# The first latent projection (fc1) computed in quads of seven products instead of plain groups

### What is the reference?

```python
x = x + layernorm(attn_ref(layernorm(x), Wqkv, bqkv, Wo, bo))      # 4 x 2048 tokens of 4096
h = layernorm(x)                                                   # "hid" below
logits = h @ gate_w                                                # 8 experts
s = sum of the two largest logits of a token
shared = (relu(h @ up_w) ** 2) @ down_w                            # 4096 -> 8192 -> 4096
latent = h @ fc1_w                                                 # 4096 -> 2048
moe = (latent @ expert_w) * s                                      # 2048 -> 2048
x = x + layernorm(shared + moe @ fc2_w)
```

### What does the change do?

Two of the 16 latent chunks stay plain and come first; the other 14 are computed by 7 quads of seven products, with 4 PSUM banks. The quads of fc1 and of both halves of up share one numbering (0 to 6, 7 to 22, 23 to 38) and one function. In all of them the products run in the order M5, M2, M1, M6, M7, M3, M4 (it was M3, M5, M1, M6, M2, M7, M4), and ScalarE copies three banks of a quad (M5, M2, M1) where it copied four. The router's matmuls follow the two plain chunks. The sums of `hid` are made at the head of fc1. The roles of the eight weight units, the order of the ring's slots and some addresses are new: `moe` and the second half of `hb` start at 144 KB. Of `hid_sums`, `block_sum` and `combine` the new text is shown; `wait_block` and `first_left` only wait.

```diff
+RING = (192, 176, 184, 200)
+T_EX, T_F, T_DA, T_DB, T_END = 2, 10, 26, 58, 82
 D_A, D_B, D_C = 64, 128, 192
 W_A, W_B = 8, 32
-SLOT_A = (2, 0, 1)
-SLOT_B = (1, 2, 0, 3)
-M3, M5, M1, M6, M2, M7, M4 = range(1, 8)
-COPIED = (M3, M5, M1, M2)
...
+F_EX = 4
+Q_UP = (7, 23)
+N_QUAD = 39
+M5, M2, M1, M6, M7, M3, M4 = range(1, 8)
 NST = 6
+SLOT_UNITS = ((4, 5), (0, 1), (2, 3), (6, 7))
+
+FIRST_UNITS = {
+    0: {"A11": 0, "A12": 1, "A21": 2, "A22": 3, "SA5": 6, "SA2": 7, "SA1": 4, "SPARE": 5},
+    Q_UP[0]: {"A11": 6, "A12": 7, "A21": 4, "A22": 5, "SA5": 2, "SA2": 3, "SA1": 0, "SPARE": 1},
+    Q_UP[1]: {"A11": 0, "A12": 1, "A21": 4, "A22": 5, "SA5": 2, "SA2": 3, "SA1": 7, "SPARE": 6},
+}
+TAKES_OVER = {"A11": "SPARE", "A12": "SA5", "A21": "SA2", "A22": "SA1",
+              "SA5": "A21", "SA2": "A12", "SA1": "A11", "SPARE": "A22"}
+FREED = {"SPARE": 0, "SA5": M5, "SA2": M2, "SA1": M1, "A21": M6, "A12": M7, "A11": M3, "A22": M4}
+LOADED = ("A11", "A12", "A21", "A22")
...
+def slot_freed(qn, slot):
+    role_of = {u: r for r, u in UNIT[qn].items()}
+    return max(FREED[role_of[u]] for u in SLOT_UNITS[slot])
+
+
+def slots_by_age(qn, slots):
+    return sorted(slots, key=lambda sl: slot_freed(qn, sl))
+
+
+SLOT_EX = slots_by_age(Q_UP[0] - 1, (0, 1, 2, 3))
+SLOT_A = slots_by_age(Q_UP[1] - 1, (0, 1, 2))
+SLOT_B = slots_by_age(N_QUAD - 1, (0, 1, 2, 3))
...
+            elif qn == Q_UP[1]:
+                if role == "A11":
+                    g.wait_ge(wt_used, W_A + 23)
+                elif role == "A21":
+                    g.wait_ge(wt_used, W_A + 24)
...
+                g.wait_ge(u_mm, 7 * (qn - 2) + M4)
             else:
...
+                g.wait_ge(u_mm, 7 * (qn - 1) + {"A12": M5, "A21": M2, "A22": M1}[role])
+            W = Wf1[2 + 2 * qn + i] if qn < Q_UP[0] else Wup[2 * (qn - Q_UP[0]) + i]
+            src = W[:, 16 * j:16 * j + 16].rearrange("p a b -> p (a b)")
...
+        def gate(h):
+            for tc in range(4 * h, 4 * h + 4):
+                for c in range(32):
+                    mm = t.matmul(psp[:, 4, 8 * tc:8 * tc + 8], hid[tc // 4][:, c, tokens(tc)],
+                                  gw[:, c], start=(c == 0), stop=(c == 31))
+            if h == 1:
+                mm.then_inc(g_mm, 1)
...
+        def bank_free(qn, k):
+            m = k + 1
+            if m in (M5, M2, M1):
+                t.wait_ge(u_cp, 3 * qn + m)
+            elif m in (M6, M7):
+                t.wait_ge(u_67, 2 * qn + m - M6 + 1)
+            elif qn < Q_UP[0]:
+                t.wait_ge(c_out, 4 * qn + (2 if m == M3 else 4))
+            else:
+                t.wait_ge(u_34, 2 * (qn - Q_UP[0]) + m - M3 + 1)
+
+        def product(q0, banks, before_bank, qn, m, w, x):
+            n = 7 * (qn - q0) + m - 1
+            if n < banks:
+                before_bank(n)
+            else:
+                bank_free(q0 + (n - banks) // 7, (n - banks) % 7)
+            for c in range(16):
+                mm = t.matmul(psp[:, n % banks], w[:, 128 * c:128 * c + 128], x[:, c],
+                              start=(c == 0), stop=(c == 15))
+            mm.then_inc(u_mm, 1)
+
...
+        def quad(q0, banks, before_bank, qn):
+            def hid_ready(n):
+                if qn == 0:
+                    t.wait_ge(hx_rdy, n)
+
+            t.wait_ge(ws_rdy, 5 * qn + 1)
+            product(q0, banks, before_bank, qn, M5, unit(qn, "SA5"), hid[1][:, 16:32])
+            t.wait_ge(ws_rdy, 5 * qn + 2)
+            product(q0, banks, before_bank, qn, M2, unit(qn, "SA2"), hid[0][:, 0:16])
+            t.wait_ge(ws_rdy, 5 * qn + 3)
+            hid_ready(8)
+            product(q0, banks, before_bank, qn, M1, unit(qn, "SA1"), x1)
+            t.wait_ge(ws_rdy, 5 * qn + 4)
+            product(q0, banks, before_bank, qn, M6, unit(qn, "A21"), x6)
+            t.wait_ge(ws_rdy, 5 * qn + 5)
+            hid_ready(12)
+            product(q0, banks, before_bank, qn, M7, unit(qn, "A12"), x7)
+            wait_block(qn, "A11")
+            hid_ready(16)
+            product(q0, banks, before_bank, qn, M3, unit(qn, "A11"), hid[1][:, 0:16])
+            wait_block(qn, "A22")
+            hid_ready(20)
+            product(q0, banks, before_bank, qn, M4, unit(qn, "A22"), hid[0][:, 16:32])
...
         t.wait_ge(ht_ev, 16)
-        fc1(0, 0)
-        fc1(1, 0)
+        fc1_first(0, 0)
+        fc1_first(1, 0)
         hid_t(7)
         t.wait_ge(ht_ev, 32)
-        fc1(0, 1)
-        fc1(1, 1)
-        for lc in range(2, 16):
-            fc1(lc, 0)
-            fc1(lc, 1)
-            if lc == 7:
...
-            if lc == 11:
+        fc1_first(0, 1)
+        fc1_first(1, 1)
+        t.wait_ge(s_gw, 16)
+        gate(0)
+        gate(1)
+
+        def first_left(bank):
+            t.wait_ge(lat_ev, bank + 1)
+
+        for qn in range(Q_UP[0]):
+            quad(0, 4, first_left, qn)
+            if qn == 3:
                 t.wait_ge(g_top, 1)
                 for tc in range(8):
                     mm = t.matmul(psp[:, 5 + tc // 4, tokens(tc)],
                                   scol[:, tc:tc + 1].broadcast_to([128, 128]), idf[:],
                                   start=True, stop=True)
                 mm.then_inc(sr_mm, 1)
+
         for mc in range(16):
             n = T_EX + mc // 2
             wait_tile(n)
             for h in range(2):
-                f = F_EX + 2 * mc + h
...
+                e = 2 * mc + h
+                bank = (e + 1) % 4
+                if e < 4:
+                    bank_free(Q_UP[0] - 1, 3 + e)
                 else:
...
+                    t.wait_ge(moe_ev, e - 3)
+                if e == 0:
+                    t.wait_ge(lat_ev, 4)
+                    t.wait_ge(c_out, 4 * Q_UP[0] - 4)
+                for c in range(16):
+                    if e == 0 and c == 14:
+                        t.wait_ge(c_out, 4 * Q_UP[0])
+                    mm = t.matmul(psp[:, bank], wf[ring_slot(n)][:, 2048 * (mc % 2) + 128 * c:2048 * (mc % 2) + 128 * c + 128],
+                                  lat[:, c, 512 * h:512 * h + 512], start=(c == 0), stop=(c == 15))
+                mm.then_inc(f_mm, 1)
...
+        def hid_sums(k):
+            for p in range(4):
+                c = slice(4 * p, 4 * p + 4)
+                if k == 0:
+                    ins = v.tensor_add(x6[:, c], b11[:, c], b12[:, c])
+                elif k == 1:
+                    ins = v.tensor_add(x1[:, c], b11[:, c], b22[:, c])
+                elif k == 2:
+                    ins = v.tensor_add(x7[:, c], b21[:, c], b22[:, c])
+                elif k == 3:
+                    ins = v.tensor_sub(b12[:, c], b12[:, c], b22[:, c])
+                else:
+                    ins = v.tensor_sub(b21[:, c], b21[:, c], b11[:, c])
+                ins.then_inc(hx_rdy, 1)
...
+        def block_sum(qn, k):
+            first = qn == 0 or qn in Q_UP
             if k == 0:
...
+                for role in ("A11", "A12"):
+                    v.wait_ge(wo_un_ld[UNIT[qn][role]], UNIT_LD[qn][role])
+                if not first:
                     v.wait_ge(u_mm, 7 * (qn - 1) + M6)
...
+                elif qn == Q_UP[0]:
                     v.wait_ge(wt_used, 8)
...
+                elif qn == Q_UP[1]:
                     v.wait_ge(dn_mm, D_A + 64)
                 ins = v.tensor_add(unit(qn, "SA5")[:], unit(qn, "A11")[:], unit(qn, "A12")[:])
...
+        def combine(qn, banks, more):
+            q0 = max(q for q in (0,) + Q_UP if q <= qn)
+            p5, p2, p1, pe_ = (temps(qn)[k][:] for k in range(4))
+            h1, h2 = slice(0, 512), slice(512, 1024)
+
+            def bank(m):
+                return psp[:, (7 * (qn - q0) + m - 1) % banks]
+
+            def output(i, cols, src):
+                c = 2 * (qn - q0) + i
+                dst = hb[c // 16][:, c % 16, cols]
+                v.scalar_tensor_tensor(dst, src, 0.0, src, ALU.max, ALU.mult).then_inc(c_out, 1)
+
+            if qn > 0:
+                v.wait_ge(c_out, 4 * qn)
+            v.wait_ge(u_cp, 3 * qn + 3)
+            v.tensor_sub(pe_, p1, p2)
+            v.drain()
+            v.tensor_sub(p1, p1, p5)
+            v.drain()
+            v.wait_ge(u_mm, 7 * qn + M6)
+            v.tensor_add(pe_, pe_, bank(M6)).then_inc(u_67, 1)
+            if more:
+                block_sum(qn + 1, 0)
+            v.wait_ge(u_mm, 7 * qn + M7)
+            v.tensor_add(p1, p1, bank(M7)).then_inc(u_67, 1)
+            if more:
+                block_sum(qn + 1, 1)
+            v.drain()
+            v.wait_ge(u_mm, 7 * qn + M3)
+            if qn < Q_UP[0]:
+                l0 = 2 + 2 * qn
+                v.tensor_add(lat[:, l0, h2], p5, bank(M3)).then_inc(c_out, 1)
+                v.tensor_add(lat[:, l0 + 1, h2], pe_, bank(M3)).then_inc(c_out, 1)
+            else:
+                v.tensor_add(p5, p5, bank(M3))
+                v.tensor_add(pe_, pe_, bank(M3)).then_inc(u_34, 1)
                 v.drain()
+                output(0, h2, p5)
+                output(1, h2, pe_)
+            if more:
```

(206 more changed lines are left out.)

229 lines of the change are left out of this document (44 added, 185 removed).

### What does the profiler show before the change?

One profiled execution on the slowest core, in us unless ns is written; L12 is line 12 of the kernel. 1 busy time (PEld: TensorE's weight loads), 2 busy tenths in 40 slices (PEclk: granted clock), 3 DMA queues, 4 the chain that ended last, 5 costly groups with the idle time before them and its releaser, 6 DMA issues.

```text
span 3175.7 us, 38556 instructions; the slowest of 8 cores (3159.4 to 3175.7 us)
## 1 busy us (share of the span) xinstructions
PE 3079.3 (97%) x15672; PEld 1503.3 (47%) x15672; DVE 1045.2 (33%) x1477; ACT 521.3 (16%) x773; POOL 273.6 (9%) x437
## 2 busy tenths in 40 slices
PE   6899999999999999999999999999999999999995
PEld 2378446854444444444444444444444444444442
DVE  3597100042830022002556520000055565111187
ACT  2223100122740000111000101010111000000066
POOL 1000000000000000000000002121110000222000
PEclk9999999999999999999999999999999999999998
DMA  9784653412693334775545547666665546999899
GB/s 158 121 136 67 106 97 64 81 27 106 226 229 64 67 59 75 159 158 119 95 81 85 92 77 127 112 111 115 109 108 92 91 80 108 174 160 162 175 232 209
DMA packets 80525, 373.96 MB, mean 118 GB/s; under 512 B 9312, under 2 KB 9696, under 8 KB 53216
## 3 DMA queue, kind: packets, MB, share of 16 engines
q0 software_dynamic: 62352, 289.50, 54.7%
q1 hardware_dynamic: 18000, 82.00, 7.9%
HBM read 530.92 MB, written 83.89 MB: 194 GB/s over the span
## 4 chain that ended last, share of the span: by engine, by line
PE 89%; DMA 6%; DVE 2%; issue 1%; ACT 0%; POOL 0%; DVEq 0%; SPq 0%; ACTq 0%; POOLq 0%
PE psp L819 29%; PE psp L788 24%; PE psp L722 10%; PE psp L537 9%; PE psp L546 7%; PE psp L879 3%; DMA out<-xs 2%; PE psp L650 2%; PE psp L671 2%; DMA wf<-WdB 1%; PE psp L698 1%; DMA xc<-xb 1%; PE psp L593 1%; DMA out<-pt 1%; DMA pt<-out 1%
## 5 line engine op out<-in xcount | busy, mean ns | idle before, releaser
L819 PE MATMUL psp<-wf,hb 128*128 128x512 bf16 x3456 | 748.2, 380 | 6.0 <-DMA wf<-WdB 6.0
L819 PEld LDWEIGHTS psp<-wf,hb 128*128 128x128 bf16 x3456 | 338.5, 98 | 415.3 <-issue 8.8
L788 PE MATMUL psp<-hid,un 128*128 128x512 bf16 x2048 | 452.8, 379 | 0.0
L788 PE MATMUL psp<-x,un 128*128 128x512 bf16 x1536 | 342.0, 379 | 0.0
L788 PEld LDWEIGHTS psp<-hid,un 128*128 128x128 bf16 x2048 | 200.4, 98 | 241.6
L1126 DVE TENSOR_TENSOR un<-un,un 128x2048 bf16<-128x2048 bf16 x32 | 39.2, 1225 | 786.8 <-PE psp L819 645.8
L788 PEld LDWEIGHTS psp<-x,un 128*128 128x128 bf16 x1536 | 150.3, 98 | 181.2
L722 PE MATMUL psp<-hid,wf 128*128 128x512 bf16 x1024 | 225.8, 384 | 1.2 <-DVE hid L1030 1.2
L819 PE MATMUL psp<-wf,moe 128*128 128x512 bf16 x1024 | 221.2, 379 | 0.0
L537 PE MATMUL psp<-xc,w 128*128 128x512 bf16 x896 | 198.2, 383 | 8.2 <-DVE xc L898 8.2
L1437 ACT ACTIVATE tp<-psp 128x512 f32<-128x512 f32 x128 | 76.2, 597 | 683.0 <-PE psp L788 673.9
(11 more groups left out here) (171 smaller groups left out, 2442.9 us busy)
## 6 DMA issues: line engine op xcount, KB each, us to landing
un<-Wup POOLq DMA_DIRECT2D x128, 512.0 KB, 5.6
wf<-Wf POOLq DMA_DIRECT2D x32, 1024.0 KB, 9.2
wf<-WdA POOLq DMA_DIRECT2D x32, 1024.0 KB, 8.7
xc<-xb POOLq DMA_DIRECT2D x16, 1024.0 KB, 50.9
xs<-xn SPq DMA_DIRECT2D x8, 2048.0 KB, 10.3
out<-xs SPq DMA_DIRECT2D x8, 2048.0 KB, 15.7
pa_d<-stf SPq DMA_DIRECT2D x64, 256.0 KB, 5.8
pa_d<-sta POOLq DMA_DIRECT2D x64, 256.0 KB, 9.2
```

Of the source, the lines that this page charges most:

```text
L788: mm = t.matmul(psp[:, n % 8], w[:, 128 * c:128 * c + 128], x[:, c], start=(c == 0), stop=(c == 15))
L819: mm = t.matmul(psp[:, tc], src[:, c, 128 * tc:128 * tc + 128], w[:, 512 * k:512 * k + 512], start=(is_start and k == 0), stop=(is_stop an ...
```

### How long did it take before?

| what | value |
|---|---|
| median of the timed runs | 3187.29 us |
| profiled execution, own time | 3177.31 us |
| its span on the slowest core | 3175.7 us |
| TensorE (PE) busy | 3079.3 us, 97% |
| VectorE (DVE) busy | 1045.2 us, 33% |
| ScalarE (ACT) busy | 521.3 us, 16% |
| share of PE in the chain that ended last | 89% |
| load of one weight block of up (0.5 MB), issue to landing | 5.6 us, median |
| load of one 1 MB tile of down A, issue to landing | 8.7 us, median |
| granted clock of the cores, mean | 0.987 to 0.991 |

### What happened to the run time?

The changed kernel takes 3153.86 us (median of four runs, 3151.8 to 3154.5).

A forecast was written before the change was run, and what follows sets the result against it. TensorE was taken to bound the kernel where the change acts: 3187.3 us less 24.2 for 112 matmuls plus 1.6 for one new wait gives 3164.7; predicted 3164.5 us, range 3158 to 3172.

The forecast's parts named there:

- The matmuls: In fc1, seven quads cost 784 matmuls where 14 plain chunks cost 896; 112 fewer at 0.216 us save 24.2 us.
- VectorE's sums and four banks hidden: VectorE's added sums in fc1 (24 us for hid, 6 us for first blocks) stay hidden; four PSUM banks suffice.
- The feared case: Quads fall out of step; each of 7 fc1 and 32 up quads waits 0.8 us, giving 3196 us; slower: 0.02.
- The wait at the start of up's second half: M5 needs a block sum whose unit is freed only when down A ends; about 1.6 us added.
- The router only moves; its hole and low clock are paid once as before: Router behind fc1's first four groups: 3.2 us hole and about 2 us lost to low clock stay, so no change.
- The loads ahead of fc1: Before and in early fc1: no gain was forecast from changed loads; fc1's matmuls were taken to wait 1.2 us in all.
- A third term at nothing: At the expert stage's first product, after fc1: the forecast named no change in waiting and counted nothing.

### Why the prediction fell short: two waits that the new loads took away

The forecast was 3164.5 us (3158 to 3172), from 3187.3 us less 24.2 us for 112 matmuls, plus 1.6 us for one new wait. The measured time is 3153.9 us, ratio 0.989 [0.9865, 0.9914]. The direction and the main cause were right; the size was missed by 10.6 us.

**The matmuls: right, and the main cause of the outcome.** Seven quads need 784 matmuls where 14 plain chunks needed 896. Taken at 0.216 us each, the rate of a steady stage, 112 matmuls are 24.2 us, the larger part of the 33.4 us. With just 112 matmuls left out of the kernel before, fc1 fell from 245.8 to 218.6 us: 24.2 us for them, 2.6 us because a hole among the router's matmuls went (below), and 0.4 us that can't be told from scatter.

**VectorE's sums and four banks hidden: right.** The feared case, each quad waiting 0.8 us, did not come: on the profiled core all 39 quads wait 1.6 us in all, and the seven of fc1 not at all.

**The wait at the start of up's second half: right.** The first product needs a block sum whose unit is free only when down A ends. 1.6 us were forecast and the trace has 1.6 us on every core; from start to start that stretch grew by 1.8 us.

**"The router only moves; its hole and low clock are paid once as before": wrong. This is the first step that failed.** The hole is a stretch in which TensorE stands idle inside the router's 256 matmuls though nothing it waits for is seen. It took 2.0 to 3.6 us before, 2.6 in the mean of the cores, and is absent in the changed kernel. The low clock stayed in part: over the 25 us behind the router it cost 2.3 us before and 1.8 after, in the mean. Moving the router alone did not do it: the kernel then took 3184.0 us beside 3181.4, with a hole of 3.0 to 4.4 us. What did it is that the changed kernel loads little ahead: its DMA engines were busy 0.01 to 0.18 during the router, against 0.55 to 0.67 before. With two loads of 1 MB put back there, and TensorE's stream unchanged, the hole returned on all eight cores and the kernel took 3156.7 us. With the router moved in the kernel before and its loads held until the router was done, the hole went as well. Its place in the stream counts too: with 112 matmuls left out of the kernel before, 48 of them ahead of the router, no core had a hole although the DMA engines were busy 0.57 to 0.70. The diff showed the loads (eight tiles ahead of the first pair's end became one tile and four blocks of half the size), but I priced the hole as a property of the router.

**The loads ahead of fc1: the second step that failed, and the larger. The forecast put it at nothing.** The forecast took fc1's waits as 1.2 us in all, from the row of fc1's own matmuls; TensorE's wait for ScalarE before the last transposes, 2.2 to 6.3 us on the eight cores, stands on the transposes' row. The kernel before issues tiles 1 to 8 while the last row of x is still on its way; VectorE waits for that row, ScalarE after it, and TensorE after that. Those transposes stand between the first and second pair of fc1's groups (a pair is the first two latent chunks for one half of the tokens), and the changed kernel has 4.7 us less from one pair's start to the other's (23.4 to 18.7). And behind the wait the granted clock was low in part of the second pair on four of eight cores, at a cost of 0.9 us in the mean; in the changed kernel on none. With the loads of six tiles held until that row was in, and nothing else changed, the stretch between the pairs fell to 17.8 us, the clock was low in the second pair on one core, and the kernel took 3176.5 us beside 3181.4. The interval of the ratio doesn't show that difference; the traces of all eight cores do.

**A third term at nothing.** Before, the expert stage's first product waited 0.8 us on all eight cores for ScalarE to copy fc1's last bank; from start to start it cost 1.0 us. In the changed kernel no core waits there. No run takes this apart, so its cause is not shown.

**The sum.** 24.2 for the matmuls, 2.6 + 0.5 around the router, 4.7 + 0.9 for the loads ahead of fc1, 1.0 before the expert stage, less 1.8: 32.1 us, against 33.4 measured (27 to 43 by the interval). The last microsecond or two can't be told from scatter: the kernel before had medians from 3181.4 to 3188.1 us on three occasions, and the two profiled executions differ by only 25.9 us in the mean span of the cores, since the one before happened to have the attention start and down B shorter by 2.2 us each. A forecast from the profiled time, 3177.3 us, would have been 3154.7, near the result by two errors that cancel.

### What carries over to other kernels?

When a change rewrites which weights are loaded ahead, price the loads too: list what else is on the DMA engines in those microseconds and which small wait on the critical path ends with a load. A hole that the profile puts down to "issue" amid short matmuls is worth one look on every core: if it stands at the same instruction everywhere, look at the other traffic of those microseconds before moving the instructions. Here moving the router alone gained nothing, and holding the loads until it was done took the hole away but made TensorE wait for a tile instead. The hole went at a profit where fewer loads were needed there, and where 112 matmuls less had shifted the stream. A wait can cost more than its length: look at the granted clock of what runs behind it. Before the last 10 us of a forecast are argued, compare the profiled time with the timed runs; here they lay 7 to 10 us apart.

### What did the runs show of the hardware?

The router's 256 short matmuls take 26 ns each (5.64 us for 216), and their instructions can then come late. The hole stood at matmul 216 in the kernel before and at 228 once the router was moved. Ahead of it lie 664 matmuls since the last transposes in one case and 292 in the other: 372 less, 744 instructions with their weight loads, and the code has 24 waits in the 12 groups between. If each wait is one instruction, that is 768. The Trainium skill, "Runtime: NRT & Kernel Launch", section "Instruction fetch mechanics", says that an engine's instructions are fetched in blocks of 256 by a DMA queue of its own while the block before runs, and that crossing a block is "mostly hidden". Three times 256 is 768, so the spacing agrees; if the hole is such a crossing, the hiding doesn't hold here with busy DMA engines, at 2.0 to 4.4 us, and holds with quiet ones (no hole). The traces show no single fetch, so that the engine waits for such a block is argued from the place and from the loads, not seen. It is also open why one block's start shows a hole and the one 128 matmuls earlier in the same router, at 88 or 100, shows none. One candidate, an estimate from the 26 ns and the 0.216 us and not tested: the 128 matmuls ahead of the hole are all short and pass in 3.3 us, while the 128 ahead of the earlier start hold 28 to 40 long ones and take 9 to 11 us, so the hole stands where the least time is given. With 112 matmuls left out, such a start would come 8 long matmuls behind the router, 4.8 us after the one before, and no core has a hole there.

The granted clock fell around the router in every kernel, so that the mean of a window lies between 1.2 and 2.4 GHz (0.5 and 1.0): 0.71 over the router and 0.89 over the 20 us after it on the profiled core before, 0.94 and 0.93 after. Before it fell there, TensorE had done only short matmuls, with or without the hole. It also fell around the last transposes, during TensorE's wait or in the transposes behind it: 0.52 over the 10 us from 915 us on the profiled core before. Where such a wait was 2.2 to 6.4 us, 13 of 24 cores had part of the second pair at the low clock; with the wait gone, 2 of 24 did.
